# Key-tile additions in pairs of heads, rewritten first and last steps and a new step order in a two-layer attention and expert kernel

## The edit

GpSimd's additions now take two heads at a time (`mix` and `mixb` each have their own), and each waits for its own two heads only; the tiles added up in layer 0 are 1, 2, 4 and 5 instead of 1, 2, 3 and 4. The first steps: the first two weight matrices are split one by one (`upper_weights`, `lower_weights`), the lower parts after the group norm's variance; ScalarE writes `act_hi` straight from the input with scale and bias, in channel tiles; the refinement of the inverse root takes fewer instructions; TensorE waits for one channel tile and one matrix at a time. The last steps: the closing products of channel tile 0 are ended before those of tile 1, and VectorE's addition and the store go by channel tile. `ORDER` is new throughout: ten unread matmuls stand ahead of the first projections instead of behind them, and 13 more stand in four other places.

```diff
-ADDED = {(0, 0): (1, 2, 3, 4), (0, 1): (1, 2, 3, 4)}
+ADDED = {(0, 0): (1, 2, 4, 5), (0, 1): (1, 2, 4, 5)}
...
-    "q10 w10 t1 q2 t1 q1 t1 q1 t1 q2 t2 q1 t2 q1 t2 q2 t1 q1 t2 q1 t1 q1 t2 r1 t2 m1 r1 t1 m1 t1 m1 t2 m2 t1 m2 "
...
+    "q5 w10 q6 t3 q2 t2 q1 t2 q3 t1 q1 t4 q2 t1 q1 t1 q1 t1 r1 t4 w4 r1 m1 w6 q1 m1 t1 m1 t3 m2 t2 m1 t1 m2 t1 m1 "
+    "t1 m1 r1 t1 m1 t3 m1 t1 m1 t2 m1 t2 m2 r1 n1 m1 t1 m2 t1 l1 m3 t1 m1 t5 m1 t1 m3 t1 r1 w2 t1 m1 t1 m2 t1 m1 "
...
+    "w1 l1 p3 x1 l1 x3 l1 x2 p3 x1 p1 l1 x3 l1 x6 l2 x39 "
...
-        if kind == "mixb" and added_up(s) and s[4] != min(ADDED[s[1], s[3]]):
+        if kind in ("mix", "mixb") and added_up(s) and s[4] != min(ADDED[s[1], s[3]]):
             add("add", s)
...
-                    hold(acc_read, no["acc"][s])
-                    sp.dma_start(out.rearrange("(k p) t -> p k t", p=P)[:, :, half(hf)],
-                                 x_res[:, :, half(hf)]).then_inc(stored[hf], 16)
+                    for k in range(CT):
+                        if k == 0:
+                            hold(summed, hf + 1)
+                        else:
+                            hold(acc_read, no["acc"][s])
+                        sp.dma_start(out[P * k:P * k + P, half(hf)], x_res[:, k, half(hf)]).then_inc(stored[hf], 16)
...
-                if s[0] == "mixb" and added_up(s) and s[4] != seed(s):
-                    _, st, g, hf, k = s
+                if s[0] in ("mix", "mixb") and added_up(s) and s[4] != seed(s):
+                    kind, st, g, hf, k = s
                     a = first(st, hf, k)
-                    read(("mix",) + s[1:])
+                    e = 0 if kind == "mix" else 2
+                    before = added(st, g, hf)[added(st, g, hf).index(k) - 1]
                     read(s)
-
-                    pool.wait_ge(mixed, no["mix"][("mix", st, g, hf, seed(s))])
-
-                    if k != added(st, g, hf)[1]:
-                        pool.wait_ge(tile_added, no["add"][s] - 1)
-                    pool.tensor_tensor(psums[:, :, a:HALF], psums[:, :, a:HALF], tile_of(s)[:, :, a:HALF],
-                                       ALU.add).then_inc(tile_added, 1)
+                    if before == seed(s):
+
+                        pool.wait_ge(mixed, no["mix"][("mix", st, g, hf, before)])
+                    else:
+                        pool.wait_ge(tile_added, no["add"][(kind, st, g, hf, before)])
+                    pool.tensor_tensor(psums[:, e:e + 2, a:HALF], psums[:, e:e + 2, a:HALF],
+                                       tile_of(s)[:, e:e + 2, a:HALF], ALU.add).then_inc(tile_added, 1)
...
+                if hf == NH - 1 and j >= ET - 2:
+
+                    mm = down(j, 0)
+                    if j == ET - 1:
+                        mm.then_inc(ended, 1)
+                        down(ET - 2, 1).then_inc(downed, 1)
+                        down(ET - 1, 1).then_inc(downed, 1)
+                    return
...
-                    act.wait_ge(xt_ready, no["split"][s])
-                    act.copy(act_hi[:, :, half(hf)], xt[:, :, :]).then_inc(acts_hi, 1)
+                    act.wait_ge(offsets, 1)
+                    for k in range(CT):
+                        act.activation(act_hi[:, k, half(hf)], x_in[:, k, half(hf)], ACT.Identity,
+                                       bias=small[:, 7, k, 0:1], scale=small[:, 6, k, 0:1]).then_inc(split_hi, 1)
...
+            def lower_weights(m):
+
+                dve.wait_ge(weights_in[0], 16)
+                dve.wait_ge(turned_hi, m + 1)
+                dve.tensor_tensor(w_lo[:, m, :, :].rearrange("p k c -> p (k c)"), staged[:, m, :],
+                                  f(w_hi[:, m, :, :]).rearrange("p k c -> p (k c)"), ALU.subtract).then_inc(turned_lo, 1)
...
-                    link(dve.tensor_tensor(small[:, 3, :, 1], small[:, 2, :, 1], small[:, 3, :, 0],
-                                           ALU.subtract))
-                    dve.tensor_scalar(small[:, 4, :, 0], small[:, 3, :, 1], 1e-5, None,
-                                      ALU.add).then_inc(gn_var, 1)
+                    dve.scalar_tensor_tensor(out=small[:, 4, :, 0], in0=small[:, 2, :, 1], scalar=1e-5,
+                                             in1=small[:, 3, :, 0], op0=ALU.add, op1=ALU.subtract).then_inc(gn_var, 1)
+                    lower_weights(0)
                     dve.wait_ge(gn_root, n)
-                    refine(small[:, 5, :, 0], small[:, 4, :, 0], small[:, 5, :, 1])
-
-                    link(dve.tensor_tensor(small[:, 6, :, 0], small[:, 5, :, 0], gnw[:, 0, :], ALU.mult))
+                    y, var, tmp = small[:, 5, :, 0], small[:, 4, :, 0], small[:, 5, :, 1]
+                    dve.tensor_tensor(small[:, 3, :, 1], y, gnw[:, 0, :], ALU.mult)
+                    link(dve.tensor_tensor(tmp, var, y, ALU.mult))
...
                     for k in range(CT):
                         ins = dve.tensor_scalar(xt[:, k, :], x_in[:, k, half(hf)], small[:, 6, k, 0:1],
                                                 small[:, 7, k, 0:1], ALU.mult, ALU.add)
-                    ins.then_inc(xt_ready, 1)
-                    dve.wait_ge(xt_ready, n)
-                    dve.wait_ge(acts_hi, no["acts"][s])
-                    dve.tensor_tensor(act_lo[:, :, half(hf)], xt[:, :, :], f(act_hi[:, :, half(hf)]),
-                                      ALU.subtract).then_inc(acts_lo, 1)
+                    link(ins)
+                    for k in range(CT):
+                        dve.wait_ge(split_hi, CT * (n - 1) + k + 1)
+                        dve.tensor_tensor(act_lo[:, k, half(hf)], xt[:, k, :], f(act_hi[:, k, half(hf)]),
+                                          ALU.subtract).then_inc(split_lo, 1)
+                    if n == 1:
+                        lower_weights(1)
...
-                    dve.tensor_tensor(rest_of[:, 0, :], ps_acc[:, 0, :], rest_of[:, 0, :], ALU.add)
+                    dve.tensor_tensor(rest_of[:, 0, :], ps_acc[:, 0, :], rest_of[:, 0, :], ALU.add).then_inc(summed, 1)
+                    if hf == NH - 1:
+                        dve.wait_ge(downed, no["up"][("up", hf, ET - 1)])
                     dve.tensor_tensor(rest_of[:, 1, :], ps_acc[:, 1, :], rest_of[:, 1, :],
                                       ALU.add).then_inc(acc_read, 1)
```

More of the change, by code:

```diff
@@ L354, in bass_hybrid_kernel @@
         gn_root = sem("gn_root")
-        xt_ready = sem("xt_ready")
+        split_hi = sem("split_hi")
+        split_lo = sem("split_lo")
+        turned_hi = sem("turned_hi")
+        turned_lo = sem("turned_lo")
         logged = sem("logged")
@@ L391, in bass_hybrid_kernel @@
         downed = sem("downed")
+        ended = sem("ended")
+        summed = sem("summed")
         stored = [sem(f"stored{hf}") for hf in range(NH)]
@@ L498, in _ @@
                     hf = s[1]
-                    hold(acc_read, no["acc"][s])
-                    sp.dma_start(out.rearrange("(k p) t -> p k t", p=P)[:, :, half(hf)],
-                                 x_res[:, :, half(hf)]).then_inc(stored[hf], 16)
+                    for k in range(CT):
[4 more added lines that the diff above has]
+                        sp.dma_start(out[P * k:P * k + P, half(hf)], x_res[:, k, half(hf)]).then_inc(stored[hf], 16)
             for hf in range(NH):
-                sp.wait_ge(stored[hf], 16)
+                sp.wait_ge(stored[hf], 16 * CT)
         @block.gpsimd
@@ L565, in _ @@
                     lower, source = weights(w_lo, n)
-                    pool.wait_ge(weights_lo, n)
+                    if n > 1:
+                        pool.wait_ge(weights_lo, n - 1)
                     pool.wait_ge(weights_in[n], 16)
-                    pool.wait_ge(weights_hi, n + 1)
+                    pool.wait_ge(weights_hi, n)
                     pool.tensor_tensor(lower, source, f(weights(w_hi, n)[0]), ALU.subtract).then_inc(weights_lo, 1)
@@ L716, in times_down, with down @@
                     pe.wait_ge(out_read, len(no["norm"]))
[L717 to L720, removed]
+                def down(i, ct):
+                    return split(ps_acc[:, ct, :], expert(i, CT + ct), (gated_hi[:, i % GATES, :], gated_lo[:, i % GATES, :]),
+                                 i == 0, i == ET - 1)
+                if hf == NH - 1 and j >= ET - 2:
[5 more added lines that the diff above has]
+                    return
+                down(j, 0)
+                down(j, 1).then_inc(downed, 1)
             for s in steps:
@@ L724, in _ @@
                 if kind == "warm":
-                    pe.wait_ge(weights_hi, 1)
+                    pe.wait_ge(turned_hi, 1)
                     acc = bank(next(u for u in steps[steps.index(s):] if slotted(u)))[:, 0:HALF]
@@ L738, in _ @@
                     _, st, g, w, hf = s
-                    key = ("parts", hf) if st else ("split", hf)
-                    pe.wait_ge(acts_lo, no["acts"][key])
-                    pe.wait_ge(weights_lo, 3 if st else 1)
+                    if st:
```

(71 more changed lines are left out.)

## What the kernel has to compute

```python
def _L0_conv_ref(x, norm_w, norm_b, qkv_w, qkv_b, proj_w, proj_b):
    xn = group_norm(xf, norm_w, norm_b)            # 32 groups of 8 channels
    qkv = jnp.einsum('oc,bct->bot', qkv_w, xn) + qkv_b[None, :, None]
    weight = jnp.einsum('bct,bcs->bts', q * scale, k * scale)
    weight = jax.nn.softmax(weight.astype(jnp.float32), axis=-1).astype(qkv.dtype)
    a = jnp.einsum('bts,bcs->bct', weight, v).reshape(b, c, T)
    hout = jnp.einsum('oc,bct->bot', proj_w, a) + proj_b[None, :, None]
    return (xf + hout).reshape(b, c, H, W)
...
    x = _L0_conv_ref(x, ...)
    t = _to_tokens(x)
    t = t + _L1_attn_ref(_ln_t(t), ...)            # causal attention, 8 heads
    t = t + _L1_ffn_ref(_ln_t(t), ...)             # 32 experts of width 64, the best 2 weigh in
    x = _from_tokens(t, x)
```

## The kernel as it stood

| what | before |
|---|---|
| time, median of 3 runs | 455.34 us (454.52 to 458.15) |
| the profiled execution's own time | 457.29 us |
| its span, slowest of 8 cores (core 6) | 455.6 us |
| spans of the 8 cores | 445.7 to 455.6 us |
| TensorE busy | 404.4 us, 89% of the span |
| VectorE busy | 245.4 us, 54% |
| ScalarE busy | 222.2 us, 49% |
| GpSimd busy | 140.8 us, 31% |
| GpSimd's additions to `psums` (L599) | 12 of about 4.6 us, 128x2048 each |
| share of TensorE in the chain that ended last | 75% |
| share of VectorE in it | 12% |

### Profiler output for the unedited kernel

How to read it: one execution, slowest core, us unless ns; L and a number is a source line. 1 busy time by engine, 2 the same in 40 slices (tenths; PEclk the granted TensorE clock), 3 DMA queues, 4 the chain that set the end, 5 groups by cost and what they waited for, 6 DMA issues and landing times.

```text
span 455.6 us, 6316 instructions; the slowest of 8 cores (445.7 to 455.6 us)
## 1 busy us (share of the span) xinstructions
PE 404.4 (89%) x2404; PEld 260.1 (57%) x2404; DVE 245.4 (54%) x329; ACT 222.2 (49%) x327; POOL 140.8 (31%) x91
## 2 busy tenths in 40 slices
PE   0379889799998799899989899999999899899995
PEld 0258453444443545355667656476457678688884
DVE  3645965666768955331457488664614455531221
ACT  2322355356557156724823444626975754444440
POOL 4080406503803540560000000000354785444431
PEclk9999979799999799957999999999999999999999
DMA  8256560000000000600320716000220220001001
GB/s 197 83 132 146 132 146 2 0 1 0 0 1 2 0 0 1 140 1 1 85 55 1 197 35 138 1 1 2 70 70 6 79 57 1 1 4 42 2 0 46
DMA packets 11997, 21.42 MB, mean 47 GB/s; under 512 B 2368, under 2 KB 2368, under 8 KB 11840
## 3 DMA queue, kind: packets, MB, share of 16 engines
q1 hardware_dynamic: 11968, 21.02, 18.5%
HBM read 7.38 MB, written 1.05 MB: 19 GB/s over the span
## 4 chain that ended last, share of the span: by engine, by line
PE 75%; DVE 12%; ACT 5%; issue 4%; DMA 2%; SPq 1%; DVEq 0%; ACTq 0%
PE ps_slots L807 12%; PE ps_acc L663 10%; PE ps_slots L774 9%; DVE tops L1175 7%; PE ps_slots L608 7%; PE ps_acc L677 6%; PE ps_slots L609 6%; PE ps_slots L610 6%; PE ps_acc L608 3%; PE ps_acc L610 3%; PE ps_acc L609 3%; DMA probs<-mats_dram 2%; PE ps_slots L874 2%; PE ps_slots L705 2%; DVE act_lo L1209 1%
## 5 line engine op out<-in xcount | busy, mean ns | idle before, releaser
L1175 DVE TENSOR_REDUCE tops<-ps_slots 128x2 bf16<-128x1024 f32 (+2 forms) x112 | 121.0, 1112 | 60.4 <-PE ps_slots L774 42.4
L977 ACT ACTIVATE probs<-ps_slots 128x1024 f32<-128x1024 f32 (+3 forms) x70 | 62.6, 919 | 53.9 <-PE ps_slots L807 41.2
L774 PE MATMUL ps_slots<-stacks 96*128 96x512 f32 (+2 forms) x224 | 74.6, 429 | 14.2 <-DVE tops L1175 6.5
L807 PE MATMUL ps_slots<-stacks 97*128 97x512 f32 (+3 forms) x224 | 76.5, 428 | 2.7 <-DVE res_norm L1228 1.0
L774 PEld LDWEIGHTS ps_slots<-stacks 96*128 96x128 f32 x224 | 39.7, 206 | 44.1 <-DVE tops L1175 17.3
L807 PEld LDWEIGHTS ps_slots<-stacks 97*128 97x128 f32 x224 | 41.4, 202 | 34.3 <-issue 21.9
L581 POOL TENSOR_TENSOR stacks<-x_in,stacks 128x512 fp32r<-128x512 f32 x16 | 20.9, 1331 | 125.7 <-ACT stacks L1041 125.7
L587 POOL TENSOR_TENSOR w_lo<-nat,w_hi 128x512 fp32r<-128x512 f32 x32 | 41.3, 1291 | 51.6 <-ACT w_hi L1063 51.6
L599 POOL TENSOR_TENSOR psums<-psums,probs 128x2048 f32<-128x2048 f32 x8 | 36.7, 4588 | 62.3 <-ACT probs L977 61.7
L1287 DVE SCALAR_TENSOR_TENSOR nat<-ps_slots,nat 128x512 f32<-128x512 f32 x32 | 22.1, 691 | 55.8 <-PE ps_slots L610 47.6
L1063 ACT CAST w_hi<-nat 128x512 fp32r<-128x512 f32 x32 | 19.8, 620 | 46.5 <-DVE nat L1287 46.5
(11 more groups left out here) (157 smaller groups left out, 645.0 us busy)
## 6 DMA issues: line engine op xcount, KB each, us to landing
stacks<-nat SPq DMA_DIRECT2D x96, 128.0 KB, 2.4
x_in<-experts_dram SPq DMA_DIRECT2D x16, 256.0 KB, 2.8
x_in<-x_in_dram SPq DMA_DIRECT2D x4, 256.0 KB, 4.8
probs<-mats_dram SPq DMA_DIRECT2D x2, 512.0 KB, 8.2
probs<-mats_dram SPq DMA_DIRECT2D x1, 1024.0 KB, 10.3
out_dram<-res_norm SPq DMA_DIRECT2D x2, 512.0 KB, 2.8
sel_w<-sel_dram SPq DMA_DIRECT2D x1, 32.0 KB, 7.7
gnw<-norm_dram SPq DMA_DIRECT2D x1, 2.0 KB, 7.0
```

Of the source, the lines that this page charges most:

```text
L774: mm = pe.matmul(acc[:, HALF * e:HALF * e + n_keys], q_st[0:MID, g, j, P * i:P * i + P], k_st[0:MID, g, j, HALF * kh:HALF * kh + n_keys], ...
L807: mm = pe.matmul(at[:, a:HALF], k_st[0:MID + 1, g, j, P * k:P * k + P], q_st[0:MID + 1, g, j, HALF * hf + a:HALF * hf + HALF], start=True, ...
L977: done(act.activation(tile_of(s)[:, e:e + 2, a:HALF], acc[:, :, a:HALF], ACT.Exp, scale=SCALE), s)
L1175: done(dve.reduce_max(tops[:, kh, 2 * pr:2 * pr + 2, i], acc[:, :, 0:cols(st, i, kh)], AX_X), s)
```

## A guess before measuring

TensorE was taken to bound the kernel nearly everywhere except the first 19 us and the last microseconds. Gains of 4.5 us (start), 1 us (end) and 1 us (order and clock) sum to 6.5 us: 448.8 us, between 443.5 and 453.5.

## Measured

The kernel now needs 4.0% less time.

| what | before | after |
|---|---|---|
| time, median of 4 runs each | 454.93 us (454.05 to 458.15) | 436.23 us (435.52 to 448.77) |
| ratio after to before | | 0.9597, 95% interval 0.955 to 0.9644 |
| span of the profiled execution | 455.6 us | 434.3 us |
| spans of its 8 cores | 445.7 to 455.6 us | 432.4 to 434.3 us |
| mean granted clock of its cores | 0.955 to 0.974 | 0.984 to 0.992 |

The kernel became 4.0% faster, by 18.3 us (0.0403 x 454.93). One run after, 448.77 us, had two cores at a clock of 0.92 beside six at 0.98 or more, and is left out of the ratio.

What follows compares the result with a forecast made beforehand.

Steps and rivals of the forecast that it cites:

- First and last steps: Kernel's start and end: 4.5 us earlier carried through to the middle, and about 1 us saved after the last matmul.
- the read of the group-norm product: VectorE's read in the first steps, at 13.09 us before: needing no weights, it can come near 10.6 us, giving about 2.4 us.
- GpSimd's additions are not on the path that sets the end ... I count 0: GpSimd's additions: not on the path that sets the end, so changing them counts 0 us.
- the pairs would free `psums` earlier, for 0: GpSimd's additions taken in pairs free `psums` earlier, counted as 0 us.
- 1 us gained for order and clock together: New order and clock, 0.83 and 0.72 in two stretches before: 1 us gained, the unread matmuls' cost included.
- 13 extra unread matmuls: In the new order: cost up to 3 us at 0.23 us each, but stand where TensorE waits and may hold the clock.

## Looking back

### Why the prediction was wrong

The prediction gave 448.8 us, in a range of 443.5 to 453.5, and the kernel took 436.23. It had the direction and one of the two parts of the gain, the first and last steps.

**The main cause** of the 18.3 us is the choice of the key tiles that GpSimd adds up. With tiles 1 to 4 its three additions of about 4.6 us follow one another at 0.17 us, and a VectorE maximum of 8 elements for each partition, which reads two tensors from SBUF, stood still for 3.49 us behind one; TensorE waited 3.05 us for it and then ran at 1.2 GHz for most of 8 us, 6.4 us in all. With tiles 1, 2, 4, 5 alone, and nothing else changed, there is a gap of 2.56 us between the first two additions, the maximum takes 0.16 us, and the kernel took 445.62 us against 457.15, a ratio of 0.976 (0.9699 to 0.982), 10.9 us. With the tiles and additions left as they were and only this maximum rewritten as a reduction of one tensor into a tensor of its own, it took 0.17 us in the midst of an addition, and the kernel 447.72 us against 456.55 (0.9834, 0.9756 to 0.9913). The Trainium skill (SBUF — State Buffer, "Who interferes with whom") states that a VectorE instruction with two SBUF inputs contends with a GpSimd instruction that reads SBUF, because its second input comes through a read interface that the two engines share, and that a `tensor_reduce` never contends on this chip; both traces agree, with 3.49 us for the one form and 0.17 us for the other.

In the changed kernel itself the maximum is let in without such a gap: the additions of two heads stand back to back, and it was held 0.56 us, until the first of them ended, on all eight cores. The old tiles put back in the changed kernel were not tried, so that the tiles are what brings the maximum in there too rests on the kernels above, not on such a run.

**First and last steps: right in size, in part by another way.** The prediction carried 4.5 us from the start and 1 us from the end. The first logits began 4.3 us earlier, and 1.4 us went from the stretch behind the last matmul; with these steps alone the kernel took 451.02 us against 457.15 (0.9877, 0.9804 to 0.995), 5.6 us. But the read of the group-norm product was to come at 10.6 us, for 2.4 us, and came at 12.03 instead of 13.09, since it then waited for a transfer of parameters. And with these steps alone the first logits came only 2.6 us earlier on the median core (28.5 us instead of 31.1); the rest came with the new order, whose ten matmuls that nobody reads stand ahead of the first projections.

**"GpSimd's additions are not on the path that sets the end ... I count 0": the step that failed.** The choice of the tiles has no term in the sum at all, and the additions were set at nothing without a reason. It looked safe: GpSimd was idle for two thirds of the span, and no TensorE wait of the profile named it. But the additions reached the path through VectorE, and the tiles alone were worth 10.9 us. The sign stood in the trace of before: an instruction of 8 elements for each partition that took 3.49 us while its like takes 0.16, and ended with an addition of another engine. The profile put the wait of TensorE down to VectorE's row maxima, which were not slow themselves.

**That the pairs would free `psums` earlier, for 0: the number fits, by two effects against each other.** With the pairs alone the kernel took 456.53 us (1.0034, 0.9993 to 1.0075): the halves followed one another without a gap, and in the profiled execution the maximum was held 8.06 us on five of eight cores, which took 447.8 to 454.2 us, and 1.16 us on the other three, which took 438.5 to 442.5. With additions four heads wide put back in the changed kernel it took 436.62 us (0.9617, 0.956 to 0.9673).

**"1 us gained for order and clock together": wrong in both.** The new order alone gave 455.91 us (1.0045, 1.0011 to 1.0079), with another maximum held 4.23 us and TensorE waiting 3.29 us behind it; the old order put back in the changed kernel gave 435.91 us (0.9612, 0.9551 to 0.9674). So the order and its 13 extra unread matmuls can't be told from nothing in the time: what the new order gains up to the first logits (26.3 us instead of 28.0 on the median core), it gives back from there to the last matmul (403.8 us instead of 401.6). The clock, on the other hand, was most of the size that the prediction missed: in the slowest core's stretch from 80 to 100 us it went from 0.83 to 1.00, and from 190 to 220 us from 0.72 to 1.00, 3.4 and 8.4 us where 12.6 were missed. The prediction had left these falls in place but for its 1 us; the first one was the result of the hold.

**The sum.** The ratios of tiles alone and ends alone give 0.976 x 0.9877 = 0.964, and 0.9597 (0.955 to 0.9644) was measured for the whole change. What is left, about 0.4%, is within the intervals.

**What stays open.** From 190 to 220 us the slowest core of before, core 6, lost (1 - 0.72) x 30 = 8.4 us to the clock, behind a wait of TensorE of 2.14 us ahead of layer 1's first logits. The profile names nothing that ended it; transfers of the stacked queries and keys were under way at that time. The first row is of the timeline (start, duration, the wait in brackets); the other two are of windows (stretch, busy us of each engine, clock, DMA share, GB/s).

```profile
191.73 0.41 PE L774 MATMUL ps_slots<-stacks 96*128 96x128 f32 x2 [2.14 <-issue]
...
180.00:200.00 20.00, 17.86 (x90) 10.00 (x90) 7.67 (x11) 10.67 (x13) 11.97 (x3) 0.83 0.35 81
200.00:220.00 20.00, 20.00 (x112) 10.20 (x114) 4.70 (x6) 10.77 (x12) 1.66 (x1) 0.75 0.00 1
```

This wait differed from core to core (2.14 us on core 2 too, 1.83 on core 5, 0.69 on core 7, none at that place on cores 0, 1, 3 and 4, which waited 0.71 to 1.45 us some 5 us later). From 180 to 220 us the clock cost 8.4 us on core 6, 5.0 on core 5, 1.8 on cores 2 and 4 and nothing on the others; core 6 took 455.6 us, core 5 451.4 and the median core 447.5. So this loss goes with the slowest core's lag, 8.4 us of loss and 8.1 us of lag, and the time is that of the slowest core: of the 9.7 us that the tiles alone took from the slowest core's span (453.5 to 443.7), 7.4 came to the median core (448.6 to 441.3), near the 6.4 us of the first hold, and the rest from the smaller lag. The wait was seen again with the new ends alone and with the rewritten maximum, and with tiles 1, 2, 4, 5 it was 0.4 us at most at that place. Why the tiles change it was not tried.

### What to carry to other kernels

An engine that has time to spare can still be on the path if its instructions hold up those of another: look in the trace for small instructions that take many times what their like take (3.49 us for 0.16 here), and see whose instruction ends when they do. Then see whether TensorE comes to wait for the held one, since a hold of 2.88 us without such a wait cost nothing that could be measured here (436.62 us against 436.23). A gap between the blocking instructions and a form with one SBUF input for the blocked one both helped (0.976 and 0.9834); halving the blocking one alone did not in the kernel's time (1.0034). A wait of 3 us of TensorE cost twice that here, since the clock fell behind it: count both.

### What the runs showed of the hardware

- A VectorE instruction that waits for a GpSimd addition does not always get in when that addition ends. A maximum of 8 elements for each partition was held 8.06 us over several additions of about 2.4 us in a row with the additions in pairs of heads alone, on five cores, and 1.16 us on the other three cores of the same execution. What decides between the two was not found.
- What the clock takes back for a wait is not in proportion to it. Behind TensorE's wait of 3.05 us in the kernel before it was 0.50 from 84 to 88 us, and at 1.00 from 92 to 96 us. Behind a wait of 2.14 us on core 6 it stood at 0.50 from 194 to 210 us, though TensorE was busy for all of these 16 us; core 2, with the same wait of 2.14 us, had 0.91 on the mean from 180 to 200 us and 1.00 from there.
